# Ternary feed-forward network: the product of value and gate on GpSimd, values made one tile ahead of the maximum

## Chip, core and metric

One NeuronCore of a Trainium2 chip runs the whole program. The metric is device time in microseconds of one execution; lower is better. The kernel before takes 2135.5 us, the median of three runs (2132.89 to 2136.09).

## What is computed

The program is a stack of four layers, each an attention and a feed-forward network with a residual. The change lies in the last network, on 16 batches of 128 tokens with 256 features:

```python
def bit_linear(x, w, b):
    gamma_x = jnp.clip(jnp.max(jnp.abs(x), axis=-1, keepdims=True), 1e-05, None)
    scale_x = 127.0 / gamma_x
    x_dq = jnp.clip(jnp.round(x * scale_x), -128.0, 127.0) / scale_x
    ...
    gamma_w = jnp.clip(jnp.mean(jnp.abs(w)), 1e-05, None)
    w_dq = jnp.clip(jnp.round(w / gamma_w), -1.0, 1.0) * gamma_w
    ...
    return jnp.einsum('bsd,hd->bsh', x_ste, w_ste) + b
gate = jax.nn.silu(bit_linear(x, gate_w, gate_b))
val = bit_linear(x, val_w, val_b)
return bit_linear(gate * val, out_w, out_b)
```

Gate and value have 1024 features a token. The product of both is rounded to whole steps of its row's own maximum before the last matmul, so each row's maximum over 1024 features must be known before anything of the row can be rounded.

## The kernel before

The stage is `ternary_ffn`. It works on 16 tiles of 128 tokens (one batch each), n = 0 to 15, in four groups of four. Each engine has its own queue, written out by hand as a program of its own; it runs in order, and the engines meet at semaphores alone. `behind(engine, signal, n)` makes an engine wait until `signal` has been given for tile n; `x.at(n)` is the same number, written out.

One tile goes through these steps:

- TensorE, `up` (L3548): gates and values, each in two halves of 512 features, with two matmuls for a half, into PSUM banks of their own (`tf_gates`, `tf_vals`).
- VectorE, `halves` (L3669): scales a half and adds its bias, PSUM to SBUF. `make_pre` gives the pre-gate `tf_pre`, `make_val` the value `tf_val`. Both are single arrays of 128x1024.
- ScalarE, `silu` (L3611): `tf_gate` from `tf_pre`, two arrays in turn.
- VectorE, `measure`: the product `tf_prod` (L3687), its maximum `tf_far` over the row (L3689), then three steps on one number a row: `tf_size`, `tf_per`, `tf_scale_o` (L3691 to L3693). `tf_prod` is one array.
- ScalarE, `round_product`: lifts the product by a big constant (`tf_shifted`, L3615), takes it away again (`tf_rounded`, L3618), which rounds it.
- TensorE, `turn_product` (L3563): eight transposes of the rounded product; ScalarE, `move` (L3623): PSUM to SBUF (`tf_ht`); TensorE, `go_down` (L3570): the last matmul.
- VectorE, `finish` (L3700): scales and adds to the residual row `x`; SyncE stores the row.

TensorE's queue, for tile n, is the following; it is the same in both kernels but for line numbers:

```python
if n + 1 < B:
    up(n + 1, vals, w.v, val_made, valued)
if n % GROUP == 2 and n // GROUP < LASTG:
    turn_rows(n // GROUP + 1)
if n >= 1:
    go_down(n - 1)
if n + 2 < B:
    up(n + 2, gates, w.g, pre_made, gated)
turn_product(n)
```

In the first two tiles of a group ScalarE and VectorE also prepare the rows of the next group: ScalarE normalises four rows (L2073) and lifts them (L2096), VectorE takes their maximum and scales (`norm.scales`, L2080 to L2085, and `spread_scales`, L3661) and rounds them (L2105). GpSimd adds the output's bias to the residual rows (L3539), and at tile 4 takes the reciprocal root for the rows of the last group (`norm.root`, L2065), whose variance VectorE makes at tile 2 (`tail_add`) and whose result VectorE's `norm.shifts` (L2069) reads at tile 3.

Of the kernel before, what the change touches and what calls it, by code (L numbers as in the profile page):

```python
# [9 lines left out]
ALU = mybir.AluOpType  # L10
# [3 lines left out]
B, S, H = 16, 128, 256  # L14
P = 128
# [3461 lines left out]
def ternary_ffn(nc, mem, out, stored, norm):  # L3477


    F = 1024  # L3480
# [3 lines left out]
    with ctx:  # L3484
        def sb(what, shape, dt=F32):
            return ctx.enter_context(nc.sbuf_tensor(f"tf_{what}", shape, dt))

        def bank(what, dt=F32):
            return ctx.enter_context(nc.psum_tensor(f"tf_{what}", [P, 2048 // (2 if dt == BF16 else 4)], dt))

        def signal(what):
            return Signal(ctx, nc, f"tf_{what}")

        w = mem.tf
        scale_g, scale_v = sb("scale_g", [P, B]), sb("scale_v", [P, B])
        pre, val, prod, shifted = (sb(x, [P, F]) for x in ("pre", "val", "prod", "shifted"))
        gate = sb("gate", [P, 2, F])
        rounded = sb("rounded", [P, F], BF16)
        ht = sb("ht", [P, FC, P], BF16)
        up_by, down_by = sb("up_by", [P, 1]), sb("down_by", [P, 1])  # L3500
# [5 lines left out]
        gates = [bank(f"gates{j}") for j in range(2)]  # L3506
        vals = [bank(f"vals{j}") for j in range(2)]
# [11 lines left out]
        gated, valued = signal("gated"), signal("valued")  # L3519
        pre_made, val_made, silued, multiplied = signal("pre"), signal("val"), signal("silued"), signal("multiplied")  # L3520
        chain, per_made = signal("chain"), signal("per")
        lifted, rounded_s = signal("lifted"), signal("rounded")
        turn, moved, downed, added = signal("turn"), signal("moved"), signal("downed"), signal("added")

        def behind(engine, sig, n):
            if n >= 0:
                engine.wait_ge(sig.sem, sig.at(n))

        with nc.Block() as block:
            @block.gpsimd  # L3530
            def _(pool):
                pool.memset(up_by[:, :], ROUND).then_inc(rounding_set.sem, 1)
                pool.memset(down_by[:, :], -ROUND).then_inc(rounding_set.sem, 1)
                pool.wait_ge(mem.tf_loaded.sem, 16 * 3)
                for n in range(B):
                    if n == GROUP:
                        norm.root(pool, 1, LASTG * GROUP, B)
                    pool.wait_ge(norm.normed.sem, norm.normed.at(n))
                    pool.tensor_tensor(mem.x[:, n, :], mem.x[:, n, :], w.bo[:, :], ALU.add).then_inc(biased.sem, 1)  # L3539
# [115 lines left out]
            @block.vector  # L3655
            def _(dve):
                def spread_scales(g):
                    cols = slice(g * GROUP, (g + 1) * GROUP)
                    dve.wait_ge(norm.scaled.sem, norm.scaled.at(g))
                    for scale, mean_of in ((scale_g, w.mean_g), (scale_v, w.mean_v)):  # L3660
                        dve.tensor_scalar(scale[:, cols], mem.x_step[:, cols], mean_of[:, 0:1], None, ALU.mult).then_inc(spread.sem, 1)  # L3661

                def halves(n, target, banks, scale, bias, made, done, read):
                    dve.wait_ge(spread.sem, spread.at(2 * (n // GROUP) + 1))
                    for h in range(2):
                        cols = slice(h * HALF, (h + 1) * HALF)
                        dve.wait_ge(made.sem, made.at(2 * n + h))
                        behind(dve, *read(n, h))
                        dve.scalar_tensor_tensor(target[:, cols], banks[h][:, :], scale[:, n:n + 1], bias[:, cols], ALU.mult, ALU.add).then_inc(done.sem, 1)  # L3669

                def make_pre(n):
                    halves(n, pre, gates, scale_g, w.bg, gated, pre_made, lambda n, h: (silued, 2 * (n - 1) + h))

                def make_val(n):
                    halves(n, val, vals, scale_v, w.bv, valued, val_made, lambda n, h: (multiplied, n - 1))

                def measure(n):
                    j = slice(n % 2, n % 2 + 1)

                    def step(k, ins):  # L3680
                        ins.then_inc(chain.sem, 1)
                        dve.wait_ge(chain.sem, chain.at(2 * n + k))

                    dve.wait_ge(silued.sem, silued.at(2 * n + 1))
                    dve.wait_ge(val_made.sem, val_made.at(2 * n + 1))
                    behind(dve, lifted, n - 1)
                    dve.tensor_tensor(prod[:, :], val[:, :], gate[:, n % 2, :], ALU.mult).then_inc(multiplied.sem, 1)  # L3687
                    dve.wait_ge(multiplied.sem, multiplied.at(n))
                    step(0, dve.tensor_reduce(far[:, j], prod[:, :], AX.X, ALU.max, apply_absolute_value=True))  # L3689
                    behind(dve, added, n - 2)  # L3690
                    step(1, dve.tensor_scalar(size[:, j], far[:, j], 1e-5, 1.0 / 127.0, ALU.max, ALU.mult))  # L3691
                    dve.reciprocal(per[:, j], size[:, j]).then_inc(per_made.sem, 1)
                    dve.tensor_scalar(scale_o[:, j], size[:, j], w.mean_o[:, 0:1], None, ALU.mult).then_inc(scaled.sem, 1)  # L3693

                def finish(n):
                    row = mem.x[:, n, :]
                    dve.wait_ge(scaled.sem, scaled.at(n))
                    dve.wait_ge(biased.sem, biased.at(n))
                    dve.wait_ge(downed.sem, downed.at(n))
                    dve.scalar_tensor_tensor(row, down[:, 0:H], scale_o[:, n % 2:n % 2 + 1], row, ALU.mult, ALU.add).then_inc(added.sem, 1)  # L3700

                def tail_add():
                    row = mem.x[:, B - 1, :]
                    dve.wait_ge(tail_downed.sem, 1)
                    dve.tensor_tensor(row, row, tail_od[:, H:2 * H], ALU.add).then_inc(tail_added.sem, 1)
                    dve.wait_ge(tail_added.sem, 1)
                    dve.bn_stats(mem.stats[:, B - 1, :], row).then_inc(tail_stat.sem, 1)
                    dve.wait_ge(tail_stat.sem, 1)
                    norm.variance(dve, LASTG * GROUP, B)

                spread_scales(0)
                dve.wait_ge(mem.tf_loaded.sem, 16 * 3)
                make_pre(0)
                make_val(0)
                for n in range(B):
                    g, k = divmod(n, GROUP)
                    if n + 1 < B:
                        make_pre(n + 1)
                    measure(n)
                    if n + 1 < B:  # L3720
                        make_val(n + 1)
                    if n >= 1:
                        finish(n - 1)
                    if n == 2:
                        tail_add()
                    if n == 3:
                        norm.shifts(dve, 1, LASTG * GROUP, B)
                    if k == 0 and g < LASTG:
                        norm.scales(dve, g + 1)
                        spread_scales(g + 1)  # L3730
                    if k == 1 and g < LASTG:
                        if g >= 2:
                            dve.wait_ge(turned_rows.sem, turned_rows.at(g - 1))
                        norm.round(dve, g + 1)
                finish(B - 1)
# [79 lines left out]
def layer3_ffn(nc, mem, A, out, stored, norm):  # L3815
    ctx = Stage(nc)
    with ctx:
        def sb(name, shape, dt=F32):
            return ctx.enter_context(nc.sbuf_tensor(f"tf_{name}", shape, dt))

        w = mem.tf
        mem.xnt16 = sb("xnt16", [P, HC, T], BF16)
        w.bv, w.bo = sb("bv", [P, 1024]), sb("bo", [P, H])
        ternary_ffn(nc, mem, out, stored, norm)
# [261 lines left out]
```

## Time and profile before

| | |
|---|---|
| median of the runs | 2135.5 us (2132.89 to 2136.09) |
| the profiled execution | 2126.84 us |
| its span, first to last instruction | 2125.1 us |
| busy over the span: PE, DVE, ACT, POOL | 87%, 60%, 48%, 34% |
| mean granted TensorE clock | 0.951 of 2.4 GHz |
| the stage: first pre-gate to the last row of x | 2010.39 to 2121.79 us |

Times in rows are us from the span's start; a timeline row gives start, duration of the merged instructions, engine, line, operation, output and inputs, count, and in brackets the idle time before and its releaser. PE is TensorE, DVE is VectorE, ACT is ScalarE, POOL is GpSimd. The stage is the last of the program and some 5% of it, so the windows and timelines of the stage say more of the change than the page's shares over the span. Instructions that follow one another on an engine overlap at their ends, so a step's price within a queue is read from start to start.

### The profile page before, as it was taken

The page shows a single profiled execution, that of the slowest core. Times are in us where ns is not written, and L with a number is a line of the kernel's source. Part 1 is how long each engine was busy: PE and PEld are TensorE (multiplying, and loading weights), DVE is VectorE, ACT ScalarE, POOL GpSimd, SP SyncE. Part 2 cuts the span into 40 slices and gives each one's busy share as a digit, 9 for nine tenths or more (in the row PEclk, how much of TensorE's full clock was granted, in tenths as well). Part 3 has the DMA queues.
Part 4 walks back from the last instruction along what each step waited for, and adds up shares of the span by engine and source line. Part 5 has one row for each costly group of instructions (what it writes and reads, how often), then busy time and mean ns, then how long its engine had stood idle before and what let it go on. Part 6 is the DMA issues. An engine that isn't in the chain of part 4 may idle for free. (4 is left out here: it accounts for less than half of the span.)

```text
span 2125.1 us, 42478 instructions
## 1 busy us (share of the span) xinstructions
PE 1851.6 (87%) x12215; PEld 1248.7 (59%) x12216; DVE 1264.8 (60%) x4137; ACT 1026.3 (48%) x2698; POOL 728.4 (34%) x707
## 2 busy tenths in 40 slices
PE   7999999998999888537899999979977798999765
PEld 4677777775656556414566666744544566777532
DVE  6666666665776245523543434466979644565698
ACT  5555555553333444101344444437879633544586
POOL 3333333330000105471355555643310005766410
PEclk9999999999999999767999999989999897999988
DMA  8990000000000001251487777630010111211200
GB/s 298 280 264 0 0 0 0 0 1 0 0 0 0 2 1 64 79 190 48 119 168 161 167 167 157 91 89 1 2 63 1 42 37 40 44 40 38 44 18 23
DMA packets 145607, 145.55 MB, mean 68 GB/s; under 512 B 49376, under 2 KB 133568, under 8 KB 145344
## 3 DMA queue, kind: packets, MB, share of 16 engines
q1 hardware_dynamic: 122432, 113.81, 18.8%
q0 software_dynamic: 23040, 30.01, 8.3%
q8 instruction: 75, 1.23, 0.2%
q14 instruction: 60, 0.49, 0.1%
HBM read 137.12 MB, written 66.44 MB: 96 GB/s over the span
## 5 line engine op out<-in xcount | busy, mean ns | idle before, releaser
L1709 POOL DMA_INDIRECT expert_sums<-moe_rows_in,moe_to x128 | 198.2, 1549 | 157.7 <-DMA expert_sums<-moe_rows_in,moe_to 88.7
L1782 PE MATMUL moe_gate<-moe_places,moe_xt 128*128 x512 | 175.9, 466 | 3.1 <-issue 1.9
L3324 DVE CUSTOM_DVE_ANT_0 ctxt<-wa_score,early 128x128 f32<-128x128 f32 x512 | 114.2, 286 | 97.9 <-PE wa_score L3175 97.9
L1975 DVE COPY moe_ht_e<-moe_turned 128x256 f32<-128x256 f32 x128 | 54.3, 425 | 197.4 <-PE moe_turned L1790 174.9
L570 ACT ACTIVATE ga_prob<-ga_score,ga_neg_max 128x128 f32<-128x128 f32 x256 | 99.6, 390 | 125.8 <-DVE ga_neg_max L443 125.8
L3136 POOL TENSOR_TENSOR ctxt<-ctxt,wa_top 128x512 f32<-128x512 f32 x128 | 131.6, 1040 | 74.0 <-DVE wa_top L3324 74.0
L2065 POOL TENSOR_TENSOR ln_rstd<-ln_var,half 128x4 f32<-128x4 f32 (+1 forms) x16 | 21.4, 1339 | 360.3 <-DVE ln_var L2061 360.3
L3273 ACT ACTIVATE wa_pt<-wa_turned 128x512 f32<-128x512 f32 x128 | 76.4, 598 | 135.2 <-PE wa_turned L3184 135.2
L190 POOL TENSOR_TENSOR ga_q_inv<-ga_q_sum,half 128x4 f32<-128x4 f32 x64 | 64.4, 1007 | 224.4 <-DVE ga_q_sum L426 224.4
L325 PE MATMUL ga_summed<-ga_wo,ga_out_t 128*128 128x256 f32 x512 | 121.2, 380 | 0.7 <-ACT ga_out_t L578 0.7
L1782 PEld LDWEIGHTS moe_gate<-moe_places,moe_xt 128*128 128x128 f32 x512 | 90.8, 190 | 47.5 <-issue 12.5
L249 PE MATMUL ga_proj<-early,ga_xt 128*128 128x512 f32 x252 | 118.6, 593 | 0.0
L1116 POOL DMA_INDIRECT slot_x<-early x96 | 95.6, 995 | 55.8 <-issue 27.4
L439 DVE SCALAR_TENSOR_TENSOR ga_score<-ga_scored,ga_q_inv,ga_mask 128x128 f32<-128x128 f32 x256 | 72.2, 344 | 51.6 <-PE ga_scored L297 50.1
L325 PEld LDWEIGHTS ga_summed<-ga_wo,ga_out_t 128*128 128x128 f32 x512 | 92.3, 190 | 11.0 <-ACT ga_out_t L578 1.1
L3175 PE MATMUL wa_score<-wa_keys,wa_qd 32*128 32x128 f32 x1024 | 78.9, 294 | 15.1 <-DVE wa_top L3324 9.0
L1889 ACT ACTIVATE moe_act_e<-moe_gate 128x176 f32<-128x176 f32 x128 | 40.6, 317 | 100.5 <-PE moe_gate L1782 91.5
L3184 PE MATMUL wa_turned<-ident,ctxt 128*128 128x128 f32 x512 | 84.3, 290 | 0.0
L3175 PEld LDWEIGHTS wa_score<-wa_keys,wa_qd 32*128 32x128 f32 x1024 | 66.6, 197 | 29.4 <-issue 19.3
L431 DVE COPY ga_qt<-ga_turned 128x512 f32<-128x512 f32 x63 | 43.5, 690 | 62.6 <-PE ga_turned L289 62.4
L297 PEld LDWEIGHTS ga_scored<-ga_kt,ga_qt 128*128 128x128 f32 x512 | 63.3, 191 | 23.6 <-DVE ga_qt L431 14.0
L556 ACT ACTIVATE ga_square<-ga_q_tok 128x128 f32<-128x128 f32 x256 | 75.0, 294 | 1.5 <-DVE ga_q_tok L394 1.4
(491 smaller groups left out, 4770.1 us busy)
## 6 DMA issues: line engine op xcount, KB each, us to landing
moe_places<-in_L_ffn_packed SPq DMA_DIRECT2D x128, 608.0 KB
slot_x<-zeros SPq DMA_DIRECT2D x24, 1076.0 KB, 16.6
moe_rows_in<-slot_x SPq DMA_DIRECT2D x128, 134.5 KB
wa_v<-v_ctx SPq DMA_DIRECT2D x16, 180.0 KB, 3.2
early<-in_L_xattn_Wq SPq DMA_DIRECT2D x5, 512.0 KB, 7.9
x<-in_x SPq DMA_DIRECT2D x4, 512.0 KB, 9.7
ga_wo<-in_L_xattn_Wo SPq DMA_DIRECT2D x1, 2048.0 KB, 15.3
expert_sums<-zeros SPq DMA_DIRECT2D x2, 1024.0 KB, 8.1
```

The lines of the kernel that those rows point to most:

```text
L249: last = pe.matmul(proj[m % 2][:, :], lhs[:, c, :], weight[:, c, :], start=(c == 0), stop=(c == HC - 1))
L325: last = pe.matmul(summed[:, 0:H], out_t[:, h, :], w.wo[:, h, :], start=(h == 0), stop=(h == NH - 1))
L556: last = act.activation(square[:, h, :], q_tok[:, n % 2, h * D:(h + 1) * D], ACT.Square, accum_out=q_sum[:, n % 2, h:h + 1])
L570: last = act.activation(prob[:, n % 2, part], score[:, n % 2, part], ACT.Exp, bias=neg_max[:, n % 2, h:h + 1], accum_out=total[:, n % 2, h ...
L1116: pool.indirect_dma_start(out=self.mem.slot_x, out_offset=bass.IndirectOffsetOnAxis(ap=self.slot_to[:, t, k:k + 1], axis=0), in_=self.mem. ...
L1709: pool.indirect_dma_start(out=mem.sums[j % SUMS], out_offset=bass.IndirectOffsetOnAxis(ap=to[:, j:j + 1], axis=0), in_=y[:, j, :], in_offs ...
L1782: last = pe.matmul(both[j % 2][:, 0:2 * FE], xt[:, j % 2, c, :], packed[:, place, c * 2 * FE:(c + 1) * 2 * FE].rearrange("p a n -> p (a n) ...
L3136: pool.tensor_tensor(unit, unit, top[:, k % LOWS, :].unsqueeze(2).to_broadcast([P, QUAD, P]), ALU.subtract).then_inc(lowered.sem, 1)
L3175: last = pe.matmul(score[(QUAD * u + r) % 3][:, x * P:(x + 1) * P], w.qd[rows, j % 2, QUAD * u + x, :], w.keys[rows, j % 2, QUAD * u + x, ...
L3184: last = pe.transpose(turned[k % 2][:, x * P:(x + 1) * P], low[:, k % LOWS, x, :], mem.ident[:, :])
L3273: act.activation(pt[:, (k // 2) % 2, :, k % 2, :], turned[k % 2][:, :].rearrange("p (x m) -> p x m", x=QUAD), ACT.Exp).then_inc(pt_moved.s ...
L3324: ins = dve.tensor_tensor_reduce(unit[:, x, :], score[k % 3][:, x * P:(x + 1) * P], w.table[:, k, x, :], 1.0, NEVER, ALU.add, ALU.max, top ...
```

## The change

The product moves from VectorE to GpSimd, at the head of each tile there. The value gets two arrays, used in turn. VectorE makes the value of tile n+1 ahead of the maximum of tile n, right behind the pre-gate of n+1, where it made it behind the maximum and the steps on it. GpSimd's product waits for the gate, for the value, until ScalarE has lifted the last product, and for `tf_per` of the last tile.

```diff
-        pre, val, prod, shifted = (sb(x, [P, F]) for x in ("pre", "val", "prod", "shifted"))
-        gate = sb("gate", [P, 2, F])
+        pre, prod, shifted = (sb(x, [P, F]) for x in ("pre", "prod", "shifted"))
+        gate, val = sb("gate", [P, 2, F]), sb("val", [P, 2, F])
...
+                def multiply(n):
+                    pool.wait_ge(silued.sem, silued.at(2 * n + 1))
+                    pool.wait_ge(val_made.sem, val_made.at(2 * n + 1))
+                    behind(pool, lifted, n - 1)
+                    behind(pool, per_made, n - 1)
+                    pool.tensor_tensor(prod[:, :], val[:, n % 2, :], gate[:, n % 2, :], ALU.mult).then_inc(multiplied.sem, 1)
+
                 pool.wait_ge(mem.tf_loaded.sem, 16 * 3)
                 for n in range(B):
+                    multiply(n)
                     if n == GROUP:
                         norm.root(pool, 1, LASTG * GROUP, B)
...
-                def halves(n, target, banks, scale, bias, made, done, read):
+                def halves(n, target, banks, scale, bias, made, done, read, free):
...
-                        behind(dve, *read(n, h))
+                        behind(dve, read, free(h))
...
-                    halves(n, pre, gates, scale_g, w.bg, gated, pre_made, lambda n, h: (silued, 2 * (n - 1) + h))
+                    halves(n, pre, gates, scale_g, w.bg, gated, pre_made, silued, lambda h: 2 * (n - 1) + h)
...
-                    halves(n, val, vals, scale_v, w.bv, valued, val_made, lambda n, h: (multiplied, n - 1))
+                    halves(n, val[:, n % 2, :], vals, scale_v, w.bv, valued, val_made, multiplied, lambda h: n - 2)
...
-                    dve.wait_ge(silued.sem, silued.at(2 * n + 1))
-                    dve.wait_ge(val_made.sem, val_made.at(2 * n + 1))
-                    behind(dve, lifted, n - 1)
-                    dve.tensor_tensor(prod[:, :], val[:, :], gate[:, n % 2, :], ALU.mult).then_inc(multiplied.sem, 1)
...
                     if n + 1 < B:
                         make_pre(n + 1)
+                        make_val(n + 1)
                     measure(n)
-                    if n + 1 < B:
-                        make_val(n + 1)
```

VectorE's queue for one tile n of the last group before: the pre-gate of n+1, product and maximum of n, the value of n+1, the output of n-1.

```order
L3669 SCALAR_TENSOR_TENSOR tf_pre<-tf_gates,tf_scale_g,early 128x512 x2
L3687 TENSOR_TENSOR tf_prod<-tf_val,tf_gate 128x1024
L3689 TENSOR_REDUCE tf_far<-tf_prod 128x1
L3691 TENSOR_SCALAR tf_size<-tf_far 128x1
L3692 RECIPROCAL tf_per<-tf_size 128x1
L3693 TENSOR_SCALAR tf_scale_o<-tf_size,tf_mean_o 128x1
L3669 SCALAR_TENSOR_TENSOR tf_val<-tf_vals,tf_scale_v,tf_bv 128x512 x2
L3700 SCALAR_TENSOR_TENSOR x<-tf_down,tf_scale_o,x 128x256
```

And the same place now:

```order
L3677 SCALAR_TENSOR_TENSOR tf_pre<-tf_gates,tf_scale_g,early 128x512 x2
L3677 SCALAR_TENSOR_TENSOR tf_val<-tf_vals,tf_scale_v,tf_bv 128x512 x2
L3693 TENSOR_REDUCE tf_far<-tf_prod 128x1
L3695 TENSOR_SCALAR tf_size<-tf_far 128x1
L3696 RECIPROCAL tf_per<-tf_size 128x1
L3697 TENSOR_SCALAR tf_scale_o<-tf_size,tf_mean_o 128x1
L3704 SCALAR_TENSOR_TENSOR x<-tf_down,tf_scale_o,x 128x256
```

The product has left the queue, and the value of n+1 stands ahead of the maximum of n.

TensorE's queue now, from the transposes of one tile (n-1) to those of the next (n), in the last group:

```order
L3571 MATMUL tf_turned<-ident,tf_rounded 128x128 x8
L3556 MATMUL tf_vals<-tf_v,tf_xnt 128x512 x4
L3578 MATMUL tf_down<-tf_o,tf_ht 128x256 x8
L3556 MATMUL tf_gates<-tf_g,tf_xnt 128x512 x4
L3571 MATMUL tf_turned<-ident,tf_rounded 128x128 x8
```

Nothing moved here: `tf_vals` is the value of n+1, and it stands behind the transposes of n-1, in the kernel before as now.

GpSimd's queue of the stage before:

```order
L3532 MEMSET tf_up_by 128x1
L3533 MEMSET tf_down_by 128x1
L3539 TENSOR_TENSOR x<-x,tf_bo 128x256 x4
L2065 TENSOR_TENSOR ln_rstd<-ln_var,half 128x4
L3539 TENSOR_TENSOR x<-x,tf_bo 128x256 x12
```

And now, from tile 2 to tile 5:

```order
L3539 TENSOR_TENSOR tf_prod<-tf_val,tf_gate 128x1024
L3547 TENSOR_TENSOR x<-x,tf_bo 128x256
L3539 TENSOR_TENSOR tf_prod<-tf_val,tf_gate 128x1024
L3547 TENSOR_TENSOR x<-x,tf_bo 128x256
L3539 TENSOR_TENSOR tf_prod<-tf_val,tf_gate 128x1024
L2065 TENSOR_TENSOR ln_rstd<-ln_var,half 128x4
L3547 TENSOR_TENSOR x<-x,tf_bo 128x256
L3539 TENSOR_TENSOR tf_prod<-tf_val,tf_gate 128x1024
L3547 TENSOR_TENSOR x<-x,tf_bo 128x256
```

Each bias addition now stands behind the product of its tile, and the reciprocal root behind the product of tile 4.

## Rows read from the trace of the kernel before

**Rows 1.** Windows; columns: length, PE, PEld, DVE, ACT, POOL busy, PEclk, DMA share, GB/s
```profile
2010.39:2042.44 32.05, 18.87 (x109) 9.42 (x108) 31.40 (x64) 23.95 (x32) 7.53 (x9) 0.87 0.06 17
2042.44:2068.92 26.48, 17.95 (x107) 9.39 (x105) 25.94 (x50) 22.54 (x30) 2.78 (x4) 0.81 0.06 20
2068.92:2095.30 26.38, 15.52 (x108) 8.77 (x106) 25.86 (x51) 22.54 (x30) 2.78 (x4) 0.94 0.06 21
2095.30:2121.80 26.50, 14.27 (x95) 7.99 (x92) 19.93 (x36) 17.54 (x19) 0.00 (x0) 0.86 0.06 21
```

**Rows 2.** Timeline of VectorE, one tile of the last group
```profile
2095.30 1.22 DVE L3687 TENSOR_TENSOR tf_prod<-tf_val,tf_gate 128x1024 f32<-128x1024 f32 x1
2096.55 1.22 DVE L3689 TENSOR_REDUCE tf_far<-tf_prod 128x1 f32<-128x1024 f32 x1
...
2098.18 1.40 DVE L3669 SCALAR_TENSOR_TENSOR tf_val<-tf_vals,tf_scale_v,tf_bv 128x512 f32<-128x512 f32 x2
2099.50 0.47 DVE L3700 SCALAR_TENSOR_TENSOR x<-tf_down,tf_scale_o,x 128x256 f32<-128x256 f32 x1
2099.89 1.40 DVE L3669 SCALAR_TENSOR_TENSOR tf_pre<-tf_gates,tf_scale_g,early 128x512 f32<-128x512 f32 x2
2101.20 1.21 DVE L3687 TENSOR_TENSOR tf_prod<-tf_val,tf_gate 128x1024 f32<-128x1024 f32 x1
```

**Rows 3.** Timeline of ScalarE, the same tile
```profile
2092.28 1.24 ACT L3615 ACTIVATE tf_shifted<-tf_prod,tf_up_by,tf_per 128x1024 f32<-128x1024 f32 x1 [1.19 <-DVE tf_per L3692]
2093.61 1.15 ACT L3618 ACTIVATE tf_rounded<-tf_shifted,tf_down_by 128x1024 bf16<-128x1024 f32 x1
2094.82 1.23 ACT L3611 ACTIVATE tf_gate<-tf_pre 128x512 f32<-128x512 f32 x2
...
2098.19 1.24 ACT L3615 ACTIVATE tf_shifted<-tf_prod,tf_up_by,tf_per 128x1024 f32<-128x1024 f32 x1 [1.23 <-DVE tf_per L3692]
```

**Rows 4.** Timeline of TensorE, the same tile
```profile
2094.82 0.62 PE L3563 MATMUL tf_turned<-ident,tf_rounded 128*128 128x128 bf16 x8 [1.76 <-ACT tf_rounded L3618]
2095.27 1.03 PE L3548 MATMUL tf_vals<-tf_v,tf_xnt 128*128 128x512 bf16 x4
```

**Rows 5.** Timeline of VectorE and ScalarE, first tiles of a group
```profile
2073.51 1.21 DVE L2080 TENSOR_REDUCE ln_top<-tf_rows_of 128x4 f32<-128x1024 f32 x1
...
2075.45 1.40 DVE L3669 SCALAR_TENSOR_TENSOR tf_pre<-tf_gates,tf_scale_g,early 128x512 f32<-128x512 f32 x2
2076.28 1.23 ACT L3611 ACTIVATE tf_gate<-tf_pre 128x512 f32<-128x512 f32 x2 [1.37 <-DVE tf_pre L3669]
...
2078.32 2.06 ACT L2096 ACTIVATE tf_rows_of<-tf_rows_of,tf_up_by,ln_scale 128x256 f32<-128x256 f32 x4
...
2080.29 1.23 ACT L3615 ACTIVATE tf_shifted<-tf_prod,tf_up_by,tf_per 128x1024 f32<-128x1024 f32 x1
```

**Rows 6.** GpSimd's rows with VectorE's beside them (timeline), and a group of the page
```profile
2010.43 2.78 POOL L3539 TENSOR_TENSOR x<-x,tf_bo 128x256 f32<-128x256 f32 x4 [4.29 <-DMA tf_bo<-in_L_ffn_out_b]
2011.71 1.40 DVE L3669 SCALAR_TENSOR_TENSOR tf_val<-tf_vals,tf_scale_v,tf_bv 128x512 f32<-128x512 f32 x2
...
2034.87 1.02 POOL L2065 TENSOR_TENSOR ln_rstd<-ln_var,half 128x4 f32<-128x4 f32 x1 [21.66 <-DVE ln_var L2061]
2035.87 3.76 POOL L3539 TENSOR_TENSOR x<-x,tf_bo 128x256 f32<-128x256 f32 x4
2036.07 1.61 DVE L3687 TENSOR_TENSOR tf_prod<-tf_val,tf_gate 128x1024 f32<-128x1024 f32 x1
...
L3136 POOL TENSOR_TENSOR ctxt<-ctxt,wa_top 128x512 f32<-128x512 f32 x128 | 131.6, 1040 | 74.0 <-DVE wa_top L3324 74.0
```

**Rows 7.** Timeline of VectorE, the maximum of the last tile
```profile
2112.95 1.22 DVE L3689 TENSOR_REDUCE tf_far<-tf_prod 128x1 f32<-128x1024 f32 x1
```

**Rows 8.** Timeline of TensorE in a stretch at the lower clock
```profile
2056.32 1.04 PE L3563 MATMUL tf_turned<-ident,tf_rounded 128*128 128x128 bf16 x8 [1.54 <-ACT tf_rounded L3618]
2057.15 1.91 PE L3548 MATMUL tf_vals<-tf_v,tf_xnt 128*128 128x512 bf16 x4
```

## Prediction

> **What bounds the kernel now.** The change touches the last stage alone, the ternary network, so I read the windows first, one for each group of four tiles. In the first three VectorE is busy for 98% of the time (31.40 of 32.05 us, 25.94 of 26.48, 25.86 of 26.38); the last one holds the emptying of the pipeline [rows 1]. So in this stage the end is set by VectorE's queue. The timeline of VectorE for one tile of the last group shows what stands in it: product, maximum, three tiny steps, the two halves of the next value, the last output, the two halves of the next pre-gate, and the next product 5.90 us after the first, with no gap [rows 2]. The product holds 1.25 of these, from its start to the start of the maximum.
>
> The timelines of ScalarE and TensorE for the same tile come next, since the change puts VectorE's values where they have to wait for these two. The reader is to see one sequence in them: ScalarE lifts the product (tf_shifted), 1.33 us later it rounds it, 1.21 us after that TensorE transposes the rounded product, and 0.45 us after that it begins the matmuls of a value [rows 3, 4]. Those matmuls are the values of the tile after next, queued right behind the transposes. Now that costs nothing: they start at 2095.27 and VectorE reads them at 2098.18 [rows 2, 4].
>
> **What the change removes.** VectorE loses 16 products at 1.25 us, and 5.90 becomes 4.65 a tile. ScalarE's own work is 2.54 from lifting to the next gate [rows 3] and 2.04 from there to the next lifting (4.01 less 1.97 for four rows) [rows 5], so 4.58. If only engines counted, a plain tile would take some 4.7 us.
>
> **What it adds on GpSimd.** No row shows a 128x1024 product of two full arrays there. Four additions of 128x256 back to back, as many elements, took 2.78 with four starts: the upper end. A 128x512 product, one of whose inputs is repeated along the row, took 1.04, twice that is 2.08: the lower end [rows 6]. I take 2.40, about the middle. There is one array of products, so the product of a tile waits until ScalarE has lifted the one before. That makes a loop: lifting 1.24 [rows 3], 0.06 for a handover (rounding ends at 2094.76, the transposes start at 2094.82 [rows 3, 4]), product 2.40, handover 0.06, and 1.64 from the start of the maximum to the start of lifting [rows 2, 3]. That is 5.40, under today's 5.90.
>
> In "GPSIMD Engine Reference", section "Engine selection", the Trainium skill says that two-input elementwise work belongs on VectorE, as GpSimd is about twice as slow at it. Were the dearer product simply in line with the rest, as that rule would price it, the rows' 2.40 for 1.25 would cost 16 times 1.15, or 18 us. By the rows it is not in line, as the next paragraph shows: something else ends later.
>
> **What the moved values wait for.** VectorE now makes pre-gate and value of tile n+1 ahead of the maximum of tile n. TensorE's order is unchanged: the matmuls of value n+1 stand right behind the transposes of tile n-1, and those wait for the rounding of tile n-1. So the maximum of n waits, in VectorE's queue, for a chain that begins with the lifting of n-1: 1.33 to rounding, 1.21 to the transposes, 0.45 to the matmuls of the value, 0.60 until the first half of it is done, 0.06 handover, 1.32 for the two halves on VectorE [rows 2 to 4]. The 0.60 is an estimate: the four matmuls take 1.03, which overlap; half of that is the lower end, all of it the upper. The maximum starts 4.97 after the lifting of n-1; the product, on GpSimd, was ready after 1.24 + 0.06 + 2.40 = 3.70. With 1.64 from maximum to lifting the loop closes at **6.61 us a tile**, against 5.90. The work taken off VectorE becomes idle time ahead of the value.
>
> **The sum, group by group.** The limits of the windows are the starts of the products of tiles 4, 8 and 12 [rows 1].
> - Groups of tiles 4 to 7 and 8 to 11, now 26.48 and 26.38. VectorE's extra steps (maximum of the next rows and their scales, 1.94 [rows 5]; rounding) now lie in its idle time. One path remains: from the maximum of the first tile 1.63 to the output, 0.39 for it [rows 2], 1.94, 0.83 from pre-gate to gate, 4.01 to the next lifting [rows 5]: 8.80, against 1.64 + 6.61 = 8.25, so 0.55 more. Four times 6.61 and 0.55 make 26.99: +0.5 and +0.6.
> - Last group: from the maximum of tile 12 to that of tile 15 now 16.40 (2096.55 to 2112.95) [rows 2, 7]. After: twice 6.61, and 5.40 for the last tile, which has no value behind it: 18.62, +2.2. What follows is the same.
> - First group: the maximum of tile 4 now comes 32.05 + 1.25 = 33.30 after the first pre-gate. After: 4 times 1.32 for pre-gates and values of two tiles, 6.61, 7.16 (with the 0.55), 6.61, and one tile with a second new wait. GpSimd's rsqrt for the tail, 1.02 [rows 6], now stands behind the product of tile 4, and VectorE's shifts, in its queue ahead of pre-gate 5, wait for it. From the maximum of tile 3: 1.64, 1.30 until the product may start, 2.40, 1.02, 0.06, 0.07 for the shifts, then 2.64 for pre-gate and value: 9.13 to the next maximum. In all 34.79: +1.5.
>
> That is **+4.8 us** with TensorE at its upper level. The bias additions on GpSimd stand behind each product and end long before the next, at no cost. Outputs leave as before.
>
> **The clock.** Where TensorE ran at 1.2 GHz, transposes to value matmuls took 0.83 for 0.45, and the four matmuls 1.91 for 1.03 [rows 8]. In the new loop such a tile costs 0.38 and, for the first half, some 0.46: 0.84; now it costs nothing, since VectorE hides it. The windows show a mean granted clock of 0.81 to 0.94 [rows 1]. TensorE's gaps grow, as it does the same work in 6.61 instead of 5.90. At least one tile in a group is then low; I take five in all, +4.2. The ends are none and 14, 0 and +11.8.
>
> Sum: +9.0. The profiled execution took 2126.84 (span 2125.1) and would take 2135.8. The runs lie higher, at a median of 2135.5; I add the same 9.0: **2144.5**.
>
> **Rivals.**
> - The value is there in time and GpSimd's loop binds: 5.40 a tile, and in the first two tiles of a group ScalarE, 4.58 + 1.97 = 6.55, and 8.80 - 1.64 = 7.16. A group takes 24.5 (-1.9, twice), the first group and the last gain and lose 0.2. Sum -3.8, or -6.7 with the product at 2.08: **2128.8**. It is decided by whether the value's matmuls land 1.27 us sooner than I have them, so that the product ends last. Against it stands TensorE's order, which the diff leaves alone. 4%.
> - The group tiles repay more and TensorE stays at its upper level: +4 or less, 2139, no change that could be told. A measurement of this kernel tells 0.2%, or 4.3 us, from none. For it: in the last group the clock was high at a gap of 1.8 us ahead of the transposes [rows 4]. 13%.
> - The clock is low in nearly every tile: 4.8 + 11.8 = +16.6, 2152. 10%.
> - GpSimd and VectorE hold each other up. Four additions took 3.76 instead of 2.78 where a product of VectorE ran beside them, and that product 1.61 instead of 1.22 [rows 6]. If every half of pre-gate and value held the product up so, 2.64 a tile, the product would end 1.37 after the value, 16 times: +22 and the clock, about 2162. Against it: four additions from 2010.43 on ran beside the two halves of a value at 2011.71, and took 2.78 and those 1.40, both undisturbed [rows 2, 6]. 5%. The Trainium skill ("GPSIMD Engine Reference", "Key points") limits this contention to VectorE instructions with two SBUF inputs or in a two-port mode. Pre-gate and value read one input from PSUM; by that rule, the trace agrees, this rival falls away.
>
> **How the numbers follow.** The forecast itself, slower by +4.3 to +14, has 68%. With the low clock everywhere and the contention that makes slower 83%; the same 14%, with a part of the first rival; faster 3%. The range goes from +3 (the loop 0.1 shorter, clock high) to +17.5 (clock low throughout, the upper ends of the estimates): 2138.5 to 2153.
>
> **What would show it.** Right: the maxima lie 6.5 to 6.7 us apart in the last group (7.4 where the transposes are slow), VectorE idles 1 to 2 us a tile ahead of tf_val with TensorE's value matmuls as its releaser, and some 2 to 3 us once ahead of the shifts, with GpSimd as the releaser; GpSimd's product ends before tf_val does. Wrong: VectorE's gap stands ahead of tf_far with GpSimd as the releaser (the first or the last rival), or the products take over 3.6 us, or the spacing stays under 5.9.

## The result, and the profile after

The kernel after takes 2146.56 us against 2131.58 for the kernel before (medians of 22 runs each): ratio 1.0077, 95% interval 1.0057 to 1.0098, so some 16 us more (12 to 21). The medians themselves differ by 15.0; the ratio leaves out one run of each kernel that was far slower than all others. The profiled execution took 2148.79 us, span 2146.9, at a mean granted clock of 0.943 of 2.4 GHz (before: 2126.84, 2125.1 and 0.951). The stage, from its first pre-gate to the last row of x, took 132.38 us (2011.50 to 2143.88) for 111.40: 21.0 more. Runs and stage don't give the same figure; each profile is one execution, and in the nine profiles of this study the stage begins anywhere from 2004 to 2023 us, though no kernel differs ahead of it. Over the eight kernels measured against the one before, the runs' difference lies between 4.6 under the stage's and 1.8 above it, and the kernel after is the widest. So the kernels below are compared by the length of the stage, and the runs stand beside it.

The windows of the kernel after, cut at the first pre-gate and at the maxima of tiles 4, 8 and 12 (columns as in [rows 1]):

```profile
2011.50:2053.88 42.38, 23.98 (x112) 11.37 (x110) 33.26 (x61) 25.33 (x34) 16.18 (x11) 0.74 0.05 13
2053.88:2085.02 31.14, 18.87 (x109) 9.96 (x110) 23.81 (x46) 23.30 (x32) 12.15 (x8) 0.84 0.05 18
2085.02:2116.29 31.27, 17.93 (x108) 9.93 (x107) 23.67 (x46) 22.04 (x28) 12.17 (x8) 0.84 0.05 18
```

VectorE is no longer busy for 98% of a group as in [rows 1], but for 76% to 78%. GpSimd has 12.15 us of 31.14. No engine is full: the time is in what they wait for. The waits of the stage after (us in total, times, longest):

```profile
POOL tf_prod L3539 <- ACT tf_shifted L3623: 71.7, 15, 6.5
...
DVE tf_val L3677 <- issue: 20.5, 9, 3.6
...
DVE ln_shift L2069 <- POOL ln_rstd L2065: 3.6, 1, 3.6
DVE tf_far L3693 <- POOL tf_prod L3539: 3.4, 1, 3.4
```

VectorE's gap stands ahead of the value, as forecast, and not ahead of the maximum, which waited for GpSimd once, in the last tile. The view has no releaser for it ("issue"); the timeline of one tile of the last group shows what it was, beside [rows 2 to 4]:

```profile
2116.29 1.21 DVE L3693 TENSOR_REDUCE tf_far<-tf_prod 128x1 f32<-128x1024 f32 x1
2117.93 1.24 ACT L3623 ACTIVATE tf_shifted<-tf_prod,tf_up_by,tf_per 128x1024 f32<-128x1024 f32 x1 [2.98 <-DVE tf_per L3696]
2118.31 1.40 DVE L3677 SCALAR_TENSOR_TENSOR tf_pre<-tf_gates,tf_scale_g,early 128x512 f32<-128x512 f32 x2
2119.26 1.15 ACT L3626 ACTIVATE tf_rounded<-tf_shifted,tf_down_by 128x1024 bf16<-128x1024 f32 x1
2119.40 2.36 POOL L3539 TENSOR_TENSOR tf_prod<-tf_val,tf_gate 128x1024 f32<-128x1024 f32 x1 [4.58 <-ACT tf_shifted L3623]
2120.46 0.62 PE L3571 MATMUL tf_turned<-ident,tf_rounded 128*128 128x128 bf16 x8 [3.02 <-ACT tf_rounded L3626]
2120.92 1.03 PE L3556 MATMUL tf_vals<-tf_v,tf_xnt 128*128 128x512 bf16 x4
2121.61 1.41 DVE L3677 SCALAR_TENSOR_TENSOR tf_val<-tf_vals,tf_scale_v,tf_bv 128x512 f32<-128x512 f32 x2 [1.89 <-issue]
2122.93 1.21 DVE L3693 TENSOR_REDUCE tf_far<-tf_prod 128x1 f32<-128x1024 f32 x1
```

Rounding ends, the transposes start 0.05 later, the matmuls of the value 0.46 after them, and VectorE takes its first half 0.69 into them, after 1.89 of idle time. The product had ended at 2121.76, when the value had only just begun. The maxima are 6.64 apart.

The whole stage, as the spacing of the maxima (starts of tf_far in the timeline of VectorE):

| us | tiles 0 to 4 | tiles 4 to 8 | tiles 8 to 12 | tiles 12 to 15 |
|---|---|---|---|---|
| before | 7.44, 6.72, 7.95, 5.98 | 7.84, 6.71, 6.02, 5.91 | 7.84, 6.72, 5.91, 5.91 | 5.90, 5.91, 4.59 |
| after | 8.72, 9.95, 8.72, 9.69 | 9.70, 8.17, 6.64, 6.63 | 8.84, 8.17, 6.65, 7.61 | 6.64, 6.64, 5.48 |
| more, and forecast | +9.0, +1.5 | +4.7, +0.5 | +4.9, +0.6 | +2.4, +2.2 |

Two things that the forecast does not have make up most of the rest. The first, in the timeline of VectorE and GpSimd where the rows of the next groups are prepared:

```profile
2038.58 2.35 POOL L3539 TENSOR_TENSOR tf_prod<-tf_val,tf_gate 128x1024 f32<-128x1024 f32 x1 [6.09 <-ACT tf_shifted L3623]
2038.75 2.20 DVE L2059 TENSOR_TENSOR ln_diff<-ln_diff 128x4 f32<-128x4 f32 x1
...
2047.28 2.35 POOL L3539 TENSOR_TENSOR tf_prod<-tf_val,tf_gate 128x1024 f32<-128x1024 f32 x1 [5.67 <-ACT tf_shifted L3623]
2049.58 1.03 POOL L2065 TENSOR_TENSOR ln_rstd<-ln_var,half 128x4 f32<-128x4 f32 x1
2050.64 0.68 DVE L2069 SCALAR_TENSOR_TENSOR ln_shift<-ln_mean,ln_rstd 128x4 f32<-128x4 f32 x1 [3.56 <-POOL ln_rstd L2065]
...
2057.84 2.35 POOL L3539 TENSOR_TENSOR tf_prod<-tf_val,tf_gate 128x1024 f32<-128x1024 f32 x1 [6.54 <-ACT tf_shifted L3623]
2057.94 2.27 DVE L2084 TENSOR_SCALAR x_step<-ln_top 128x4 f32<-128x4 f32 x1
2060.15 0.72 POOL L3547 TENSOR_TENSOR x<-x,tf_bo 128x256 f32<-128x256 f32 x1
2060.25 0.18 DVE L2085 RECIPROCAL ln_scale<-x_step 128x4 f32<-128x4 f32 x1
2060.46 0.44 DVE L3669 TENSOR_SCALAR tf_scale_g<-x_step,tf_mean_g 128x4 f32<-128x4 f32 x1
```

Four numbers a row take VectorE 2.27 us in x_step and 2.20 in ln_diff. Both begin 0.1 to 0.2 after GpSimd's product and end with it. The reciprocal right after, beside a bias addition, takes 0.18, and tf_scale_g ends with that addition. Four such long steps stand in the stage: tf_scale_g 2.19 at 2020.09, ln_diff 2.20, x_step 2.27 and x_step 2.22 at 2088.28. In the trace of before the same steps take 0.16 to 0.23. The shifts (ln_shift), 0.68 beside an addition, take 0.15 there.

The second, in the timeline of TensorE and VectorE at tile 2, at an output between the maxima of tiles 4 and 5, and at a tile where the clock was low (as in [rows 8]):

```profile
2030.51 1.03 PE L3571 MATMUL tf_turned<-ident,tf_rounded 128*128 128x128 bf16 x8 [1.01 <-ACT tf_rounded L3626]
2031.34 2.02 PE L3590 MATMUL tf_tail_od<-early,tf_tail_ot 128*128 128x256 f32 x4
2033.15 1.34 PE L3556 MATMUL tf_vals<-tf_v,tf_xnt 128*128 128x512 bf16 x4
2034.15 1.41 DVE L3677 SCALAR_TENSOR_TENSOR tf_val<-tf_vals,tf_scale_v,tf_bv 128x512 f32<-128x512 f32 x2 [3.61 <-issue]
...
2054.28 1.89 PE L3578 MATMUL tf_down<-tf_o,tf_ht 128*128 128x256 bf16 x8 [4.45 <-ACT tf_ht L3631]
2056.30 0.48 DVE L3704 SCALAR_TENSOR_TENSOR x<-tf_down,tf_scale_o,x 128x256 f32<-128x256 f32 x1 [0.72 <-PE tf_down L3578]
...
2112.85 1.03 PE L3571 MATMUL tf_turned<-ident,tf_rounded 128*128 128x128 bf16 x8 [2.78 <-ACT tf_rounded L3626]
2113.68 1.91 PE L3556 MATMUL tf_vals<-tf_v,tf_xnt 128*128 128x512 bf16 x4
```

Four matmuls of the tail stand between the transposes of tile 1 and the value of tile 3: VectorE waits 3.61 for that value, the longest of the nine waits. Where the transposes take 1.03, the maxima are 7.61 apart for 6.64. The slow clock costs once more in the first tile of the second group: the last matmul takes 1.89 at 2054.28, and VectorE waits 0.72 for it ahead of the output, a wait that isn't there in the next group, where it takes 1.05 (2094.26).

### The profile page after: what moved, and what is told of

Its sections match the earlier page's. It is cut to its first block and busy times, and to the rows that moved or that the text cites. A ratio compares the mean times of both kernels' runs of the same rounds, so it can differ in the third digit from the quotient of the medians.

```text
span 2146.9 us, 42491 instructions
## 1 busy us (share of the span) xinstructions
PE 1858.6 (87%) x12215; PEld 1252.1 (58%) x12216; DVE 1255.8 (58%) x4121; ACT 1026.7 (48%) x2698; POOL 765.0 (36%) x723
```

## Experiments

Each kernel is the changed one with the edit shown. "Stage" is its length in the profile: 111.40 before, 132.38 after. The first four share one set of runs of the kernel before (median 2130.14 of 29), the last three another (2125.54 of 24).

**1. Values early in TensorE's queue.** The matmuls of value n+2 go behind the gates of n+2, ahead of the transposes of n.

```diff
                 up(1, gates, w.g, pre_made, gated)
+                up(1, vals, w.v, val_made, valued)
                 for n in range(B):
-                    if n + 1 < B:
-                        up(n + 1, vals, w.v, val_made, valued)
...
                         up(n + 2, gates, w.g, pre_made, gated)
+                        up(n + 2, vals, w.v, val_made, valued)
```

> The changed kernel, but TensorE issues the value of tile n+2 right behind its gate, ahead of the transposes of tile n. Theory A (the value waits in TensorE's queue behind the transposes of the rounded product): the idle time ahead of tf_val goes, the maxima of the last group come 5.4 us apart instead of 6.64, and the stage (first pre-gate to last row of x, 132.4 us in the changed kernel, 111.4 before) falls to 118 to 123 us. Theory B (the cost is GpSimd's product holding VectorE's small steps): the spacing of the last group stays near 6.6 and the stage falls by less than 3. Theory C (TensorE's lower clock): stage falls by 3 to 6, spacing 6.0 to 6.6. Under A and B alike the 2.2 us steps next to GpSimd's product stay.

Measured: stage 118.77, 13.6 less than after; 2134.84, ratio 1.0032 (1.0011 to 1.0053). Timeline of VectorE and GpSimd in the last group:

```profile
2097.58 1.22 DVE L3693 TENSOR_REDUCE tf_far<-tf_prod 128x1 f32<-128x1024 f32 x1 [0.49 <-POOL tf_prod L3539]
2100.69 2.36 POOL L3539 TENSOR_TENSOR tf_prod<-tf_val,tf_gate 128x1024 f32<-128x1024 f32 x1 [2.46 <-ACT tf_shifted L3623]
2101.10 1.40 DVE L3677 SCALAR_TENSOR_TENSOR tf_val<-tf_vals,tf_scale_v,tf_bv 128x512 f32<-128x512 f32 x2
2103.08 1.22 DVE L3693 TENSOR_REDUCE tf_far<-tf_prod 128x1 f32<-128x1024 f32 x1 [0.58 <-POOL tf_prod L3539]
```

The wait ahead of the value is gone, a shorter one for GpSimd's product stands ahead of the maximum, and the spacing falls from 6.64 to 5.50. The tile with the tail's matmuls falls from 9.95 to 6.32. So TensorE's order was the cause of the 6.64, and behind it lies GpSimd's loop. The 13.6 holds the price of the clock, too: here only the first and the last two transposes were slow, and none stands ahead of a value any more. But the first tiles of the groups still take 8.73, 9.70 and 9.63, and four long small steps remain (2.20, 2.32, 2.28, 2.17).

**2. Root first.** GpSimd takes the reciprocal root of the tail ahead of the product of tile 4.

```diff
                 for n in range(B):
-                    multiply(n)
                     if n == GROUP:
                         norm.root(pool, 1, LASTG * GROUP, B)
+                    multiply(n)
```

> The changed kernel, but GpSimd takes the reciprocal root for the tail's rows ahead of the product of tile 4. If VectorE's wait ahead of the shifts (3.6 us) is a cost of its own: that wait is gone, the maxima of tiles 3 and 4 come 6.6 to 7.5 us apart instead of 9.7, the stage falls by 2 to 4 us to 128 to 130. If it only stands in for the wait for the value of tile 5: stage within 1 us of 132.4.

Measured: stage 129.0; 2147.9, ratio 1.0091 (1.0058 to 1.0125, six runs). The runs don't tell it from the kernel after; the stage does. Timeline of TensorE and VectorE:

```profile
2031.94 0.62 PE L3571 MATMUL tf_turned<-ident,tf_rounded 128*128 128x128 bf16 x8 [1.00 <-ACT tf_rounded L3626]
2032.40 1.08 PE L3590 MATMUL tf_tail_od<-early,tf_tail_ot 128*128 128x256 f32 x4
...
2046.19 0.15 DVE L2069 SCALAR_TENSOR_TENSOR ln_shift<-ln_mean,ln_rstd 128x4 f32<-128x4 f32 x1
...
2050.19 1.55 DVE L3677 SCALAR_TENSOR_TENSOR tf_val<-tf_vals,tf_scale_v,tf_bv 128x512 f32<-128x512 f32 x2 [2.04 <-PE tf_vals L3556]
```

The shifts no longer wait, and tile 3 to tile 4 takes 7.61 for 9.69, though the transposes there take 1.03. Of the 3.4, 2.1 lies in this tile; 1.6 lies from tile 1 to 2 (8.38 for 9.95), where transposes and tail matmuls were at the upper clock this time (0.62 and 1.08 for 1.03 and 2.02), and the rest cancels. Here the view names the releaser of the value: TensorE's value matmuls.

**3. Product on VectorE.** The value stays ahead of the maximum, and the product goes back to VectorE, between pre-gate and value of the next tile.

```diff
-                    multiply(n)
                     if n == GROUP:
...
                         make_pre(n + 1)
+                    multiply(n)
+                    if n + 1 < B:
                         make_val(n + 1)
```

> The changed kernel with the product back on VectorE, between pre-gate and value of the next tile; value still ahead of the maximum, two arrays of values. GpSimd has only the root and the bias additions. Theory A: the last group stays at 6.6 to 6.7 us a tile, since the value still waits for TensorE and the product lies in that wait. Theory B: the steps of 2.2 us on 128x4 (tf_scale_g, x_step, ln_diff) return to 0.2, the first tiles of the groups get 2 us shorter, and the stage falls by 7 to 10 us, to 122 to 125. If B is nothing, the stage stays at 131 to 133.

Measured: stage 121.87, 10.5 less than after; 2140.17, ratio 1.0036 (1.0013 to 1.0059). Timeline of VectorE:

```profile
2064.17 0.17 DVE L2084 TENSOR_SCALAR x_step<-ln_top 128x4 f32<-128x4 f32 x1
...
2064.59 0.23 DVE L3661 TENSOR_SCALAR tf_scale_g<-x_step,tf_mean_g 128x4 f32<-128x4 f32 x1
...
2118.66 1.21 DVE L3691 TENSOR_REDUCE tf_far<-tf_prod 128x1 f32<-128x1024 f32 x1
...
2121.99 1.21 DVE L3681 TENSOR_TENSOR tf_prod<-tf_val,tf_gate 128x1024 f32<-128x1024 f32 x1
2123.97 1.41 DVE L3669 SCALAR_TENSOR_TENSOR tf_val<-tf_vals,tf_scale_v,tf_bv 128x512 f32<-128x512 f32 x2 [0.76 <-issue]
2125.30 1.21 DVE L3691 TENSOR_REDUCE tf_far<-tf_prod 128x1 f32<-128x1024 f32 x1
```

The spacing of the last group stays at 6.64, though GpSimd does no product: that loop belongs to where the value stands. The long steps and the wait for the root are gone with GpSimd's product, and so are two of the four slow transposes on the path. Against that VectorE's queue has the product again, which costs 1.1 ahead of the first maximum and eats part of the gain in the first tiles; the 10.5 is what remains of all these.

**4. Value behind the maximum.** The product stays on GpSimd, and the value goes back behind the steps on the maximum.

```diff
                         make_pre(n + 1)
-                        make_val(n + 1)
                     measure(n)
+                    if n + 1 < B:
+                        make_val(n + 1)
```

> The changed kernel with the value of the next tile made behind the maximum and its steps, as before the change; product on GpSimd, two arrays of values. Theory A: VectorE has no wait ahead of tf_val any more, the loop runs through GpSimd, 5.4 to 5.6 us a tile in the last group, and the stage falls by 8 to 13 us to 119 to 124. Theory B: the 2.2 us steps stay, the first tiles of the groups stay long (8 to 9.5 us), stage 128 to 132. Theory C: 126 to 130.

Measured: stage 119.77; 2140.0, ratio 1.0046 (1.0022 to 1.007). Timeline of VectorE in the last group:

```profile
2118.13 1.22 DVE L3693 TENSOR_REDUCE tf_far<-tf_prod 128x1 f32<-128x1024 f32 x1 [0.82 <-POOL tf_prod L3539]
...
2123.70 1.22 DVE L3693 TENSOR_REDUCE tf_far<-tf_prod 128x1 f32<-128x1024 f32 x1 [0.83 <-POOL tf_prod L3539]
```

Maxima 5.57 apart, bound by GpSimd: in the plain tiles the product on GpSimd alone gains 0.34 a tile. It loses more from tile 2 to 5 and from 8 to 9, at 8.4 to 9.7, where small steps of 1.87 to 2.28 and a wait of 3.10 for the root remain.

**5. Values early and root first.** The edits of 1 and 2 together.

> The changed kernel with both of the first two edits: TensorE issues the value of tile n+2 ahead of the transposes of tile n, and GpSimd takes the root ahead of the product of tile 4. Theory A with the root's wait as a cost of its own: the two add up, 118.8 less 3 to 4.3, a stage of 114.5 to 116, still above the 111.4 of the kernel before; what is left is the first tiles of groups, 9.5 to 10 us where VectorE's small steps stand beside a product of GpSimd (theory B). If the two hide one another: 117.5 to 119.

Measured: stage 115.71, 3.1 less than in 1; 2124.73, ratio 1.0004 (0.9992 to 1.0016), which is the time of before. The first tiles of the groups still take 8.72, 10.29 and 9.49, with long small steps of 2.19, 2.33, 2.33 and 2.03. If those are what is left over, they are worth some 4 times 2.1.

**6. Four products on VectorE.** Number 5, with the products of tiles 1, 3, 5 and 9, those beside which the small steps run, on VectorE right ahead of their maxima.

```diff
-                    multiply(n)
+                    if n not in (1, 3, 5, 9):
+                        multiply(n)
...
+                    if n in (1, 3, 5, 9):
+                        multiply(n)
                     measure(n)
```

> The kernel with both edits, and the products of tiles 1, 3, 5 and 9 on VectorE, right ahead of their maxima: these are the ones beside which the small steps stood. Theory B (a product on GpSimd holds VectorE's steps with two SBUF inputs or on SBUF alone until it ends): the steps of 2.2 us fall to 0.2 or, beside a bias addition, to 0.7; a first tile of a group costs 8 to 8.8 instead of 9.7, the tile behind it is no longer; stage 107 to 110.5, under the 111.4 of the kernel before. If the long steps have another cause, they stay and the stage rises by 1 to 5 over that with GpSimd's products, as VectorE has four products more.

Measured: stage 107.23, 8.5 less than in 5 and 4.2 less than before. The long steps are gone: 8.88 in experiment 5, 0.8 at their normal price, so 8.1 less in VectorE's queue, against which four products of 1.25 stand there now. By the maxima the four tiles with the steps are 5.6 shorter and the four behind them 3.2, so the 8.5 is the price of the whole edit and not of the steps alone. Timeline of VectorE at the first tile of the second group:

```profile
2051.11 0.17 DVE L2084 TENSOR_SCALAR x_step<-ln_top 128x4 f32<-128x4 f32 x1
...
2054.43 1.22 DVE L3690 TENSOR_TENSOR tf_prod<-tf_val,tf_gate 128x1024 f32<-128x1024 f32 x1
2055.68 1.22 DVE L3700 TENSOR_REDUCE tf_far<-tf_prod 128x1 f32<-128x1024 f32 x1
```

The runs: 2122.84, ratio 0.9984 (0.9956 to 1.0012). A gain over the kernel before is shown by the stage, not by the runs.

**7. Two half products.** GpSimd's product as two instructions of 128x512, back to back.

```diff
-                    pool.tensor_tensor(prod[:, :], val[:, n % 2, :], gate[:, n % 2, :], ALU.mult).then_inc(multiplied.sem, 1)
+                    pool.tensor_tensor(prod[:, 0:HALF], val[:, n % 2, 0:HALF], gate[:, n % 2, 0:HALF], ALU.mult)
+                    pool.tensor_tensor(prod[:, HALF:F], val[:, n % 2, HALF:F], gate[:, n % 2, HALF:F], ALU.mult).then_inc(multiplied.sem, 1)
```

> The changed kernel, the product on GpSimd cut in two of 128x512, back to back. Theory B, if the hold lasts as long as one instruction of GpSimd: the first held step takes 0.2 to 1.3 us instead of 2.2 and ends with a half, and the next step that reads two SBUF inputs or runs on SBUF alone is held by the other half, up to 1.2; the stage stays within 2 us of 132.4. If the hold lasts as long as GpSimd has anything queued: one step of 2.2 to 2.5 as now. Theory A: spacing in the last group unchanged at 6.6 to 6.7, as the product ends ahead of the value either way (1.2 us of room, some 0.1 used).

Timeline of GpSimd and VectorE:

```profile
2012.47 1.26 POOL L3539 TENSOR_TENSOR tf_prod<-tf_val,tf_gate 128x512 f32<-128x512 f32 x1 [2.46 <-ACT tf_shifted L3624]
2012.65 1.11 DVE L3670 TENSOR_SCALAR tf_scale_g<-x_step,tf_mean_g 128x4 f32<-128x4 f32 x1
2013.67 1.31 DVE L3670 TENSOR_SCALAR tf_scale_v<-x_step,tf_mean_v 128x4 f32<-128x4 f32 x1
2013.69 1.27 POOL L3540 TENSOR_TENSOR tf_prod<-tf_val,tf_gate 128x512 f32<-128x512 f32 x1
```

One long step of 2.19 became two, 1.11 and 1.31: each ends with one half of the product. So a step is held for the one GpSimd instruction that it meets, and the next step in line meets the next. The stage, 128.95, is 3.4 shorter than after and 1.4 below the bound expected. Two tiles have slow transposes on the path for four, 1.9 less. The tiles with held steps from 0 to 1, 2 to 3 and 4 to 5 are 0.5, 0.5 and 1.0 shorter, half of the last for a shorter wait for the last matmul (0.23 for 0.72); four other spacings are 0.14 to 0.16 longer, about what the two halves, 2.49 for 2.35, take more. The runs, 2140.53 and ratio 1.0088 (1.0055 to 1.012, five runs), don't tell it from the kernel after.

## Why the prediction was right in direction and short in size

- **The loop.** Forecast 6.61 us a tile from TensorE's order, measured 6.63 to 6.65, by the very chain that it was added up from, with 0.69 for the estimated 0.60 and its handover of 0.06. Experiment 3 shows that it holds without GpSimd's product, and experiment 1 that the place of the value's matmuls sets it. The last group came out at +2.4 for +2.2.
- **GpSimd's product and loop.** Forecast 2.40 and 5.40, measured 2.36 and, once uncovered in experiment 1, 5.50. The first rival's condition, matmuls of the value early enough, is the edit of experiment 1, and its loop is what came next. Its total was too good, since it lacks the steps that are held.
- **The wait for the root.** Forecast 2 to 3, measured 3.56; the spacing there is 9.69 for 9.13. Most of the 0.6 lies in the shifts behind the wait, 0.61 to the next start for the forecast 0.07, beside a bias addition.
- **The clock.** Forecast five low tiles at 0.84. Four on the path had slow transposes, at 2030.51, 2068.30, 2098.59 and 2112.85. One alone costs 0.97 (7.61 for 6.64); the first, with the tail's matmuls slow as well, costs 1.57 by experiment 2, and the slow last matmul adds 0.72: 5.2 for 4.2. The five was picked between none and 14, so the nearness is in good part luck.
- **The step that failed: "GpSimd and VectorE hold each other up".** The prediction tested this on the halves of pre-gate and value alone, found them undisturbed, and dropped it. They are undisturbed: two halves of a value took 1.40 wholly beside a product in experiment 1. What is held are the small steps that prepare the next group, priced at their normal 0.2 within the 1.94 and said to lie in VectorE's idle time; the first one, the reciprocal aside, that starts beside a product takes some 2.2, and from tile 4 to 5 VectorE has no idle time ahead of the value at all. The mechanism was in hand, with its row: a product of VectorE at 1.61 beside additions [rows 6]. It should have been taken to every instruction of VectorE that can meet GpSimd, however small. The Trainium skill ("SBUF — State Buffer", section "Who interferes with whom") says which these are: an instruction with two SBUF inputs, or one such as tensor_scalar in a two-port mode, shares a pair of ports with GpSimd, and whichever starts first has the pair for its whole instruction. The traces agree: ln_diff has two SBUF inputs, x_step is a tensor_scalar, both end with the product; the maximum, a tensor_reduce, stays at 1.22 beside a bias addition. In which mode x_step ran no row shows.
- **The matmuls of the tail** stand in the very chain that was added up, between transposes and value, and the sum left them out: tile 1 to 2 took 9.95 for the forecast 7.16. By experiment 2, 8.38 there at the upper clock, 1.2 of it is the tail and 1.6 the clock.
- **The numbers near the mark.** That 2144.5 was forecast and 2146.56 measured is luck: the forecast stood on 2135.5 for the kernel before, which this time took 2131.58, so the loss is 15 to 16 for 9.0. The 18 us for a dearer product in line come near that loss as well, but not by their mechanism: the spacing of 6.64 stays without GpSimd's product (experiment 3), and a plain tile is 0.34 shorter with it (experiment 4). The 2162 of the contention rival leaves out the 4.8 that its sum stands on; with it, it would be some 2166.

The account of the stage: the forecast for groups, 4.8; the low clock, 5.2; the tail's matmuls, 1.2; the root, 0.6; the spacings with long steps, beyond their own forecasts and less the clock, 2.1 and 2.1 in the first group (8.72 for 6.61, twice), 2.4 and 2.3 in the first two tiles of the next two (17.87 and 17.01 for 13.77, less 0.97 each and the 0.72): 8.9. Together 20.7 of 21.0. So +9.0 was forecast and +21.0 measured in the stage, more than the top of the range allowed; the largest missing term is the 8.9. The four long steps alone are 8.1 above their normal price. By the runs the loss is 15 to 16, inside the range; why the runs show less than the one pair of profiles is open.

## What to carry to other kernels

Work moved to GpSimd is not out of VectorE's way: a VectorE step of 0.2 us that starts beside a GpSimd instruction of 2.4 can take 2.2, so list the small steps with SBUF operands alone that stand in VectorE's queue while GpSimd works, and keep the product on VectorE in those tiles. When a step is moved ahead in one in-order queue, look up where its producer stands in the other engine's queue and read off every instruction between: here moving one line of TensorE's program shortened the stage by 13.6 us. The offload paid in the stage (4.2 us in one pair of profiles, not shown by the runs) only after the producer, the root and the four products had each been put in their place.

## What the runs showed of the hardware

- The hold lasts one GpSimd instruction: up to 2.33 beside one of 2.35, 0.95 to 1.31 beside halves of 1.27, 0.43 to 0.77 beside an addition of 0.72. RECIPROCAL on 128x4 was not held (0.18 beside an addition, and in experiments 2 and 5 beside a product), nor were the maximum and the halves that read PSUM.
- GpSimd multiplies two full 128x512 arrays in 1.27 us; with one input repeated along the row it was 1.04 [rows 6].
